# A two-layer graph network on one core: a new order of work on all engines, and other forms of three VectorE operations

## What was changed

All steps take the graph's number as an argument in place of the slot's; the order of the steps changes on all five engines. On TensorE Wh and the scores come first, q/k's second half comes before the first, and context comes before values. On VectorE the cast of q and k becomes a maximum of a tensor with itself, and two scalings become products with a tensor. The exponential of the last product is written over its PSUM bank. A few steps are cut in two, and waits are added or moved to fit.

```diff
# SyncE (the rest of the list keeps its order)
             def slot(t):
...
+                store_y(t - 5)
-                h2_split(t)
-                load_adj(t)
-                turn_h2(t)
-                store_y(t)
+                h2_split(t - 2)
+                load_adj(t + 2)
+                turn_h2(t - 2)
...
# GpSimd
             def slot(t):
-                rstd_1(t)
-                x_and_bias(t)
+                x_and_bias(t - 1)
+                rstd_1(t + 4)
+                probs_over_sum(t, 0)
+                probs_over_sum(t, 1)
+                att_low(t - 4)
+                qk_low_b(t)
+                probs_low(t, 0)
                 qk_low_a(t)
-                qk_low_b(t)
-                att_low(t)
-                probs_over_sum(t)
-                probs_low(t, 0)
+                rstd_2(t - 1)
                 probs_low(t, 1)
-                rstd_2(t)
-                result(t)
+                result(t - 4)
# TensorE
             def slot(t):
+                wh_product(t - 3)
+                scores(t)
                 pair_turned(t)
+                project_qk(t, 2, qk_b_psum, qk_b_made)
                 project_qk(t, 0, qk_a_psum, qk_a_made)
-                scores(t)
-                project_qk(t, 2, qk_b_psum, qk_b_made)
-                values(t)
-                context(t)
-                wh_product(t)
-                o_product(t)
-                h_product(t)
-                edges(t)
+                context(t - 1, h_of=t - 5)
+                values(t + 2, edges_of=t - 4)
+                o_product(t - 1)
+                h_product(t - 4, context_of=t - 1)
+                edges(t - 3, values_of=t + 2)
# ScalarE
             def slot(t):
-                edges_relu(t)
-                edges_exp(t)
+                edges_relu(t - 4)
+                wh_high(t - 3)
+                evacuate_qk(t, 2, qk_b_psum, qk_b_lo_made, qk_b_made)
+                scores_exp(t)
+                context_high(t - 1)
+                edges_exp(t - 4)
+                norm_1(t + 4)
+                norm_1_high(t + 4)
+                values_high(t + 2)
+                att_high(t - 4)
                 evacuate_qk(t, 0, qk_a_psum, qk_a_lo_made, qk_a_made)
-                norm_1(t)
-                evacuate_qk(t, 2, qk_b_psum, qk_b_lo_made, qk_b_made)
-                context_high(t)
-                scores_exp(t)
-                att_high(t)
-                values_high(t)
-                wh_high(t)
                 probs_high(t, 0)
                 probs_high(t, 1)
-                elu_parts(t)
-                norm_2(t)
+                h_relu(t - 4)
+                h_exp(t - 4)
+                norm_2(t - 1)
+                norm_2_high(t - 1)
...
+            def h_exp(u):
+                if has(u):
+
+                    act.wait_ge(relu_h_made, n(u + 1))
+                    nc.scalar.activation(ps_d[:], ps_d[:], ACT.Exp, scale=undo[:, 4:5]).then_inc(exp_h_made, 1)
# VectorE
-                    nc.vector.tensor_copy(qk_hi[:, pair_buf(t), t % 2, f0:f0 + 2], qk[:, f0:f0 + 2]).then_inc(done, 1)
+                    nc.vector.tensor_tensor(qk_hi[:, pair_buf(t), t % 2, f0:f0 + 2], qk[:, f0:f0 + 2], qk[:, f0:f0 + 2],
+                                            ALU.max).then_inc(done, 1)
...
-                    nc.vector.tensor_scalar(row_inv_scaled[:, u % 2], row_inv[:, u % 2], 2.0 ** PROB_BITS, None,
-                                            ALU.mult).then_inc(inv_scaled, 1)
+                    nc.vector.tensor_tensor(row_inv_scaled[:, u % 2], row_inv[:, u % 2], prob_scale[:], ALU.mult)\
+                      .then_inc(inv_scaled, 1)
...
-                    nc.vector.tensor_scalar(att_norm[:], att[:], att_stat[:, 3:4], None, ALU.mult)\
+                    nc.vector.tensor_tensor(att_norm[:], att[:], att_stat[:, 3:4].to_broadcast([P, S]), ALU.mult)\
                       .then_inc(att_norm_made, 1)
...
             def slot(t):
-                edges_leaky(t)
-                norm_1_stats(t)
-                norm_1_stats_done(t)
-                h2_low(t)
+                scores_mask(t)
+                norm_1_stats(t + 4)
+                norm_1_stats_done(t + 4)
+                scores_max(t)
                 variance(t + 4, 0, aggr1, var1)
+                edges_leaky(t - 4)
                 shifted(t + 4, 0, rstd1, shift1, h1_made)
-                scores_mask(t)
+                h2_low(t - 2)
+                edges_max(t - 4)
+                times_a(t - 3, 0)
+                times_a(t - 3, 1)
+                row_inverse(t)
+                context_low(t - 1)
+                att_inverse(t - 4)
+                att_over_sum(t - 4)
+                high_part(t, 2, qk_b_made, qk_b_hi_made)
+                wh_low(t - 3)
+                h1_low(t + 4)
+                values_low(t + 2)
+                residual(t - 1)
+                high_part(t, 0, qk_a_made, qk_a_hi_made)
+                norm_2_stats(t - 1)
+                norm_2_stats_done(t - 1)
                 barred_pairs(t)
-                h1_low(t)
-                high_part(t, 0, qk_a_made, qk_a_hi_made)
-                high_part(t, 2, qk_b_made, qk_b_hi_made)
-                context_low(t)
-                att_inverse(t)
-                att_over_sum(t)
-                row_inverse(t)
-                values_low(t)
-                times_a(t, 0)
-                residual(t)
-                times_a(t, 1)
-                norm_2_stats_done(t)
-                wh_low(t)
                 variance(t - 1, 1, aggr2, var2)
-                elu_and_x(t)
+                elu_and_x(t - 4)
                 shifted(t - 1, 1, rstd2, shift2, h2_made)
```

More of the change, by code:

```diff
@@ L126, in preln_gnn_two_layers @@
         att_lo = sb("att_lo", [P, S], F16)
-        exp_h = sb("exp_h", [P, E])
+        elu_x = sb("elu_x", [P, E])
+        prob_scale = sb("prob_scale", [P, H])
         relu_h = sb("relu_h", [P, E])
@@ L312, in before, with probs_split @@
                     load_w(t + 6)
-            def probs_split(t):
-                u = t - 1
+            def probs_split(u):
                 if has(u):
@@ L318, in probs_split, with turn_probs @@
                     sp.wait_ge(p_lo_made, n(2 * (u + 1), 2 * TURNS))
-            def turn_probs(t):
-                u = t - 1
+            def turn_probs(u):
                 if has(u):
@@ L331, in load_x_norm, with h2_split @@
                       .then_inc(x_norm_in[u % TURNS], 16)
-            def h2_split(t):
-                u = t - 2
+            def h2_split(u):
                 if has(u):
@@ L337, in h2_split, with turn_h2 @@
                     sp.wait_ge(h2_lo_made, n(u + 1))
-            def turn_h2(t):
-                u = t - 2
+            def turn_h2(u):
                 if has(u):
@@ L344, in turn_h2, with load_adj @@
                       .then_inc(h2_turned[u % 2], 16)
-            def load_adj(t):
-                u = t + 2
+            def load_adj(u):
                 if has(u):
@@ L351, in load_adj, with load_x_res @@
                       .then_inc(adj_in[u % TURNS], 16)
-            def load_x_res(t):
-                u = t + 2
+            def load_x_res(u):
                 if has(u):
@@ L358, in load_x_res, with store_y @@
                       .then_inc(x_res_in[u % TURNS], 16)
-            def store_y(t):
-                u = t - 5
+            def store_y(u):
                 if has(u):
@@ L366, in store_y, with h1_split @@
                       .then_inc(y_out[u % 2], 16)
-            def h1_split(t):
-                u = t + 4
+            def h1_split(u):
                 if has(u):
@@ L372, in h1_split, with turn_h1 @@
                     sp.wait_ge(h1_lo_made, n(u + 1))
-            def turn_h1(t):
-                u = t + 4
+            def turn_h1(u):
                 if has(u):
@@ L382, in slot @@
             def slot(t):
-                probs_split(t)
-                load_x_norm(t)
-                turn_probs(t)
-                h2_split(t)
-                load_adj(t)
-                turn_h2(t)
-                store_y(t)
-                h1_split(t)
-                load_x_res(t)
-                turn_h1(t)
+                probs_split(t - 1)
+                load_x_norm(t + 7)
+                turn_probs(t - 1)
+                store_y(t - 5)
+                h2_split(t - 2)
+                load_adj(t + 2)
+                turn_h2(t - 2)
+                h1_split(t + 4)
+                load_x_res(t + 2)
+                turn_h1(t + 4)
             n.run(slot, before)
@@ L402, in _ @@
             nc.gpsimd.memset(minus_half[:], -0.5).then_inc(ident_made, 1)
-            pool.wait_ge(ident_made, 2)
+            nc.gpsimd.memset(prob_scale[:], 2.0 ** PROB_BITS).then_inc(ident_made, 1)
+            pool.wait_ge(ident_made, 3)
             nc.gpsimd.affine_select(out=ident[:], in_=ident[:], compare_op=ALU.not_equal, fill=1.0, base=0,
                                     pattern=[[-1, P]], channel_multiplier=1).then_inc(ident_made, 1)
```

(164 more changed lines are left out.)

41 lines of the change are left out of this document (14 added, 27 removed).

## The computation

```python
# x: (128, 128, 512), adj: (128, 128, 128); 8 heads of 64
h = relu(layernorm(x))                                   # layer 0
q, k, v = h @ Wq.T + bq, h @ Wk.T + bk, h @ Wv.T + bv
attn = softmax(q @ k.T / 8 * (adj + adj))                # per graph and head
x = x + (attn @ v) @ Wo.T + bo
h = relu(layernorm(x))                                   # layer 1
Wh = h @ W
e = leaky_relu(Wh @ a[:512] + (Wh @ a[512:]).T, 0.2)
att = softmax(where(adj > 0.5, e, -9e15), axis=1)
x = x + elu(att @ Wh)
```

## Baseline

| | |
|---|---|
| measured, median of 3 | 2326.33 us (2323.57 to 2328.03) |
| profiled execution | 2324.02 us, span 2322.1 us |
| TensorE matmuls busy | 2080.5 us (90%) |
| VectorE busy | 1698.8 us (73%) |
| ScalarE busy | 1629.6 us (70%) |
| GpSimd busy | 1413.5 us (61%) |
| granted TensorE clock | 0.99 |

### One profiled run, no edit

The page is one execution under the profiler, slowest core; times in us unless marked ns, Lnnn a source line. Parts: engine busy times, 40 slices in busy tenths (PEclk is TensorE's granted clock), DMA queues, the critical chain, the costliest instruction groups (busy, mean ns, idle before and its releaser), DMA issues.

```text
span 2322.1 us, 53980 instructions
## 1 busy us (share of the span) xinstructions
PE 2080.5 (90%) x17551; PEld 1249.3 (54%) x17551; DVE 1698.8 (73%) x4152; ACT 1629.6 (70%) x4491; POOL 1413.5 (61%) x1416
## 2 busy tenths in 40 slices
PE   4999999999999999999999999999999999999985
PEld 3555555555555555555555555555555555555552
DVE  6677777777777777777777777777777777777774
ACT  3677777767777767777777777777777777677774
POOL 1556666666666666666666666666666666666663
PEclk9999999999999999999999999999999999999997
DMA  5455454444444444444444444444444444444432
GB/s 171 91 109 113 103 112 108 107 110 110 107 104 111 113 98 113 113 102 112 108 107 111 109 107 103 111 113 99 112 113 102 112 109 107 112 109 108 100 86 59
DMA packets 611640, 249.90 MB, mean 108 GB/s; under 512 B 545040, under 2 KB 561424, under 8 KB 610960
## 3 DMA queue, kind: packets, MB, share of 16 engines
q1 hardware_dynamic: 611600, 249.39, 46.4%
HBM read 81.53 MB, written 33.55 MB: 50 GB/s over the span
## 4 chain that ended last, share of the span: by engine, by line
DVE 37%; ACT 19%; issue 17%; POOL 13%; PE 11%; DVEq 1%; DMA 1%; ACTq 0%; POOLq 0%; SPq 0%
DVE scrap L936 5%; DVE h_parts L895 5%; ACT probs L736 4%; ACT qk L683 4%; ACT h L718 3%; ACT h L779 3%; POOL rstd L421 3%; PE ps_o L519 3%; POOL rstd L468 3%; DVE stats L959 3%; POOL p_parts L459 3%; POOL probs L445 3%; DVE x L1057 3%; DVE qk_hi L905 3%; PE ps_o L522 2%
## 5 line engine op out<-in xcount | busy, mean ns | idle before, releaser
L413 POOL TENSOR_TENSOR qk_lo<-qk,qk_hi 128x512 f16<-128x512 f32 x256 | 311.0, 1234 | 365.9 <-DVE qk_hi L905 365.9
L736 ACT ACTIVATE probs<-probs,neg_max 128x128 f32<-128x128 f32 x1024 | 395.4, 397 | 0.8 <-DVE neg_max L952 0.8
L421 POOL TENSOR_TENSOR rstd<-var_eps,minus_half 128x1 f32<-128x1 f32 x128 | 70.1, 548 | 449.5 <-DVE var_eps L911 449.5
L519 PE MATMUL ps_o<-woT_lo,ctxT_hi 128*128 128x512 f16 x512 | 195.7, 382 | 141.1 <-DVE ctxT_lo L897 141.1
L459 POOL TENSOR_TENSOR p_parts<-probs,p_parts 128x512 f16<-128x512 f32 x256 | 290.9, 1156 | 0.1
L779 ACT ACTIVATE h<-x,shift,rstd 128x512 f32<-128x512 f32 x128 | 104.2, 814 | 240.3 <-DVE shift L919 240.3
L445 POOL TENSOR_TENSOR probs<-probs,row_inv_scaled 128x512 f32<-128x512 f32 x256 | 260.3, 1036 | 3.2 <-DVE row_inv_scaled L1011 3.2
L761 ACT ACTIVATE p_parts<-probs 128x512 f16<-128x512 f32 x256 | 161.3, 630 | 124.9 <-POOL probs L445 124.8
L718 ACT ACTIVATE h<-x_norm,shift,rstd 128x512 f32<-128x512 f32 x128 | 104.2, 814 | 173.1 <-DVE shift L919 173.1
L981 DVE SCALAR_TENSOR_TENSOR leaky<-ps_v_edge,edge_relu 128x128 f32<-128x128 f32 x128 | 37.3, 292 | 236.6 <-ACT edge_relu L694 236.6
L736 ACT ACTIVATION_READ_ACCUMULATOR probs<-probs,neg_max 128x1 f32 x1024 | 202.1, 197 | 0.0
(11 more groups left out here) (131 smaller groups left out, 6420.6 us busy)
## 6 DMA issues: line engine op xcount, KB each, us to landing
x_norm<-in_x SPq DMA_DIRECT2D x128, 256.0 KB, 2.9
x_res<-in_x SPq DMA_DIRECT2D x128, 256.0 KB, 2.9
out<-y SPq DMA_DIRECT2D x128, 256.0 KB, 2.2
adj_sb<-in_adj SPq DMA_DIRECT2D x128, 64.0 KB, 1.8
h1T<-h_parts SPq DMA_TRANSPOSE x128, 3.4
pT<-p_parts SPq DMA_TRANSPOSE x128, 4.5
h2T<-h_parts SPq DMA_TRANSPOSE x128, 3.1
w_raw<-in_WkT SPq DMA_DIRECT2D x1, 1024.0 KB, 5.2
```

The source lines that it names most:

```text
L413: nc.gpsimd.tensor_tensor(qk_lo[at], qk[:, f0:f0 + 2], qk_hi[at], ALU.subtract).then_inc(done, 1)
L519: pe.matmul(dst, a_hi(c), b_lo(c), start=(c == 0), stop=False)
L736: ins = nc.scalar.activation(probs[:, u % 2, h], probs[:, u % 2, h], ACT.Exp, bias=neg_max[:, u % 2, h:h + 1], accum_out=row_sum[:, u % 2, ...
```

## On the chip

Faster: a run takes 3.4% less time than it did.

The changed kernel takes 2245.66 us (2244.13 to 2249.97, 4 runs) against 2325.37 us of the kernel before on the same chip: a ratio of 0.9659, interval 0.9643 to 0.9676, or 79.7 us less. The profiled execution's span is 2243.5 us. The likeliest case of the forecast was 2218 us.

A forecast was written before the change was run, and what follows sets the result against it. TensorE was taken to bound the kernel at 17.34 us a slot; with a ring of about 16.3 us and 0.3 us of wait left, about 0.87 us saved in some 124 slots gives 108 us: 2218 us, range 2170 to 2275.

The forecast's parts named there:

- The likeliest case of the forecast: Whole kernel: 2218 us, with chances of 0.86 for faster, 0.04 for within 0.2% and 0.10 for slower.
- its work, about 16.2 us a slot, as fixed: TensorE: the change leaves its work as it is, with a floor of about 16.2 us a slot.
- The sum: Slot of 17.34 us, floor about 16.2, some 0.3 of wait left: about 0.87 us saved in some 124 slots, 108 us.
- TensorE's wait for the low half of the context: TensorE's ps_o waiting for ctxT_lo, 141.1 us or 1.10 us a slot: should mostly go, some 0.3 us staying.
- The reason given for its lateness: VectorE: the context's low half comes late because the casts and subtractions standing before it are done first.
- The price of the new forms: VectorE: two casts go from 421 to about 689 ns each, +0.54 us a slot; att_norm should shrink from 541 ns.
- The ring through the transpose: Output product, residual, cast, statistics, rstd_2, probs_low, transpose (4.5 us), context, values, output product again: limits the slot to about 16.3 us.
- the sign that the prediction gave for a slower kernel: GpSimd's probs_low and its transpose land 1.3 us later, TensorE waits for pT every slot: about 2350 us; slower 0.10.
- VectorE, 73% busy, could pay for the longer casts: VectorE: at 73% busy it can take on the casts' extra 0.54 us a slot.

## Afterwards

### Why the prediction held, and which of its steps failed

**The time and its direction were right.** The forecast was faster, 2218 us within 2170 to 2275; measured were 2245.66 us, 79.7 us less than before instead of 108.

**That the size came out so near was in part luck.** The forecast let TensorE's wait shrink from 1.1 to 0.3 us a slot and took its work, about 16.2 us a slot, as fixed. TensorE's idle time fell by only 36 us over the run (2322.1 less 2080.5 us before, 2243.5 less 2038.0 after), because a new wait, for the turned probabilities, took the place of the old one. The larger part, 42.5 us, is that the same 17551 matmuls were busy for 2038.0 us instead of 2080.5, and this the forecast had put at nothing. Some of it is how busy time is counted: a matmul of 512 columns is booked 0.38 us although the next starts 0.22 us after it, so each break in the stream adds some 0.16 us, and between 300 and 2000 us the stream breaks 2.5 times a slot before and 1.25 times after. Over 128 slots that is an estimated 26 us; the rest stays open.

The sum has two smaller slips: by its own terms 17.34 less 16.2 less 0.3 is 0.84 us a slot and not 0.87, and 17.34 us is the length of two of the shorter slots. Eleven slots from 1000 us on took 192.8 us before, 17.5 each, and 184.0 us after, 16.7 each. Over 124 slots that difference would be some 99 us; why only 79.7 came, with the slots at the start and the end counted in, was not taken apart.

**The main cause is the new order of work; the new forms work against it.** With the new order, its split steps and the exponential's new place, but the old forms of the three VectorE operations, the kernel took 2199.8 us where the kernel before took 2322.5 us, 122.7 us less. The new forms take about 43 us of that away, and with the cast of q and k alone back as a copy the kernel took 2204.06 us: the cast is that cost.

**That TensorE's wait for the low half of the context would go was right.** It fell from 141.1 to 6.0 us. That VectorE makes this half early is needed: with it put behind a cast and the low parts of Wh, h1 and the values, TensorE waited 458.1 us for it, 3.6 us a slot, and the kernel took 2871.93 us.

**The reason given for its lateness was incomplete.** The prediction named the casts and subtractions ahead of it. It left out the larger thing on VectorE's list: 236.6 us of idle time, 1.85 us a slot, at the leaky step (the leaky_relu of the edge scores), which waits for ScalarE's edge_relu. The new order puts the scores' mask and maximum there, and 3.6 us are left. With only the leaky step and its maximum put first again the wait was 236.5 us and the kernel took 2465.49 us. But it is not a change that works by itself: in the old order, with that step moved behind the scores' maximum and ScalarE's exponential of the edges moved back to match, TensorE's values waited 494.5 us for it, because they overwrite its PSUM bank, and the kernel took 2892.08 us. The gain belongs to the order on several engines together.

**The price of the new forms was the step that failed.** The cast was put at 689 ns, the mean of a like operation of the kernel before, the low half of h, which took 682 to 694 ns each time between 200 and 2100 us and so was never held; the cast took 961 ns. The scaling of the attention was to shrink and grew from 505 to 697 ns; that is the order's doing, since in the old form it took 824 ns there. And barred (the mask of the pairs without an edge), which nobody rewrote, grew from 217 to 676 ns: the new order sets it beside GpSimd's qk_lo (the low half of q and k), and it took 678 ns with the old forms too. VectorE's busy time grew by 243 us, where the prediction had 0.54 us a slot, 69 us, for the casts and nothing else. The Trainium skill, page "SBUF — State Buffer", section "Who interferes with whom", says that a VectorE instruction with two SBUF inputs contends with a GpSimd instruction that reads SBUF, and that copies and scalings in a 2-port mode contend as well. The trace agrees: between 200 and 2100 us the maximum of a tensor with itself took 673 to 1529 ns, and with the copy back in its place that took 409 to 1254 ns, so neither form escapes. The Trainium skill, page "VectorE: DVE Perf Modes", section "The perf-mode tier table (the rule you actually need)", gives a 32-bit copy twice the rate of a 32-bit tensor_tensor; the shortest here, 409 against 673 ns with 32-bit input and 16-bit output, go that way.

**The ring through the transpose was half right.** The prediction named a chain that closes on itself from slot to slot: output product, residual, cast, statistics, GpSimd's low half of the probabilities, their transpose, context, values, output product. It put this at 16.3 us and left 0.3 us of wait. A new wait for the turned probabilities did come, but of 127.4 us in place of 18.3, or 1.0 us a slot, and the slot is 16.7 us. The cast on that chain takes 1.2 us in the stretch traced and not 0.69, and barred, 0.68 us, stands on it between the statistics and the variance and was not counted; with the cast alone as a copy the slot is 16.4 us. So the sign that the prediction gave for a slower kernel, TensorE waiting for the turned probabilities in nearly every slot, did show, and the kernel was faster all the same. And this wait is not what alone holds the slot: with the context reading a constant tensor and waiting for no transpose, the kernel took 2223.02 us, some 20 us less, VectorE was 92% busy in the middle of the run, and TensorE waited 79.5 us for the values' low half. The prediction held that VectorE, 73% busy, could pay for the longer casts; after the change, 87% busy with the time it is held, it could not. How far the kernel would fall with both the transposes and the cast out of the way was not tried.

### What to carry to other kernels

When one engine's fixed list has a step that waits every slot, move independent work ahead of that step, and first look which other engine's step is tied to it by a shared buffer: the later place of that step was worth 222 us in one order and cost 570 us in the other. Price a new form of an operation by its time beside the neighbour that it will get, not by its mean where that neighbour idles. A change that joins an order and a set of new forms is worth splitting at once; here one half earned 123 us and the other spent 43.

### What the runs showed of the hardware that was not expected

- A VectorE comparison of 128x128 elements with a constant takes 217 ns alone and 676 ns beside GpSimd's subtraction, ending 0.08 us behind it; the profile books the time held as busy time, so a busier VectorE is not one that does more.
- A wait of TensorE of some 4 us in every slot costs more than itself. With the context's low half made late, TensorE waited 458.1 us for it, and its matmuls were busy for 2299.0 us instead of 2038.0. Right behind one such wait of 4.25 us the granted clock is 0.52, near the lower of its two levels, for 3.3 us, and 1.00 from there on; the first products of the output start 0.43 us apart, and products of the same size 0.22 us apart once the clock is back. Over that whole run the clock is 0.887 against 0.988. Waits of 1.1 us a slot, as in the kernel before, had no such cost: the granted clock is 1.00 from 200 to 2100 us.
